# Deformable-convolution block 1: batches as the innermost loop, one contraction for eight pixel tiles

## What was changed

The loop of the first layer runs over four rounds of eight tiles: in a round, two tiles of each of the four batches. The values of a round are kept transposed in a buffer eight times as large. One contraction for a round (three chunks by four batches) has the weight as the stationary operand and 256 pixels as the moving one, and each batch writes its own 32 partitions of the result, so that it lies in the map's layout; the final transposes of the accumulator are gone, and there is one addition to the accumulator for a round. VectorE multiplies two banks with one instruction and frees them together. ScalarE makes three groups of hats; the fourth (two chunks) is made by VectorE as min(|d|,1)-1, with the sign of the weight rows that it meets flipped. The first half of the result goes through bias, relu, addition and statistics before the last round's contraction.

```diff
-GROUPS = ((0, 1), (2, 3), (4, 5), (6, 7, 8))
+GROUPS = ((0, 1), (2, 3), (4, 5, 6), (7, 8))
+ACT_GROUPS = len(GROUPS) - 1
...
+RCOLS = STEP * PT
...
-        VALT = sb("VALT", [CHUNK, NCHUNK * PT])
...
-        YACC = sb("YACC", [P, TILES_B * (B + 1) * C])
+        VALT = sb("VALT", [CHUNK, B, NCHUNK, RCOLS])
...
+        YACC = sb("YACC", [P, (ROUNDS + 1) * RCOLS])
...
+        PBD = [ctx.enter_context(nc.psum_tensor(f"PB{n}", [P, 512], f32)) for n in range(2)]
+        PBZ = ctx.enter_context(nc.psum_tensor("PBZ", [P, 4, 512], f32))
+        PBT = [ctx.enter_context(nc.psum_tensor(f"PB{n}", [P, 512], f32)) for n in range(6, 8)]
+        PB = PBD + [PBZ[:, n, :] for n in range(4)] + PBT
         D_BANK, Z_BANK, T_BANK, W_BANK = PB[0:2], PB[2:6], PB[6], PB[7]
...
-            def values(event):
+            def values(event, b, t):
                 act.wait_ge(S0["t_ready"], SEED + event + 1)
-                act.wait_ge(S0["w_ready"], SEED + event)
-                nc.scalar.copy(VALT[:, :], T_BANK[0:CHUNK, 0:NCHUNK * PT]).then_inc(S0["vt_done"], 1)
+                nc.scalar.copy(VALT[:, b, :, t * PT:(t + 1) * PT],
+                               T_BANK[0:CHUNK, 0:NCHUNK * PT].rearrange("p (q m) -> p q m", q=NCHUNK)
+                               ).then_inc(S0["vt_done"], 1)
...
-                    act.wait_ge(S0["hat_done"], SEED + fill0 * len(GROUPS) + len(GROUPS) - 1)
-                    column_hat(0, fill0, GROUPS[-1])
-                    with act.Fori(0, STEPS // 2) as i:
-                        for u in range(2):
-                            step = 2 * i + u
+                    with act.Fori(0, ROUNDS) as i:
+                        for b in range(B):
+                            u = b % 2
+                            step = B * i + b
                             nfill = act.snap(fill0 + step + 1)
                             used = done0 + step * 12
                             absolute(1 - u, nfill, used, (0, 1))
                             row_absolute(nfill)
+                            act.wait_ge(S0["hat_done"], nfill * ACT_GROUPS + SEED)
                             column_hat(1 - u, nfill, GROUPS[0])
-                            values(event0 + step * STEP)
+                            values(event0 + step * STEP, (b - 1) % B, 1)
                             absolute(1 - u, nfill, used, (2, 3))
                             row_hat(nfill)
                             absolute(1 - u, nfill, used, (4,))
                             column_hat(1 - u, nfill, GROUPS[1])
                             absolute(1 - u, nfill, used, (5, 6))
                             column_hat(1 - u, nfill, GROUPS[2])
-                            values(event0 + step * STEP + 1)
+                            if b == 0:
+                                act.wait_ge(S0["w_ready"], round0 + i + (SEED + 1))
+                            values(event0 + step * STEP + 1, b, 0)
                             absolute(1 - u, nfill, used, (7, 8))
-                            column_hat(1 - u, nfill, GROUPS[3])
-                    values(event0 + TILES)
+                    act.wait_ge(S0["y_done"], round0 + (SEED + ROUNDS))
+                    nc.scalar.activation(RES[:, 0:512], YACC[:, RCOLS:RCOLS + 512], ACT.Relu,
+                                         bias=BIAS[:, 0:1]).then_inc(S0["half_made"], 1)
+                    values(event0 + TILES, B - 1, 1)
...
-            for j in range(2):
-                act.wait_ge(s["res_mm"], j + 1)
-                nc.scalar.activation(RES[:, j * 512:(j + 1) * 512], D_BANK[j][:, :], ACT.Relu,
-                                     bias=BIAS[:, 0:1]).then_inc(s["x_done"], 1)
+            act.wait_ge(s["y_zero"], 2)
+            nc.scalar.activation(RES[:, 512:HW], YACC[:, RCOLS + 512:], ACT.Relu, bias=BIAS[:, 0:1]).then_inc(s["x_done"], 1)
+            nc.scalar.copy(X[:, 0:512], RES[:, 0:512]).then_inc(s["half_added"], 1)
...
+                for flipped in (WT0[SIGN_FROM:2 * SIGN_FROM, NCHUNK - 1, :], WT0[2 * SIGN_FROM:, NCHUNK - 1, :]):
+                    link(nc.vector.tensor_scalar(flipped, flipped, -1.0, None, ALU.mult))
...
+                    hat = hat_fill(parity)[:, CHUNKS[GROUPS[-1][0]][0]:]
+                    dve.wait_ge(s["abs_done"], (fill + 1) * len(CHUNKS) + SEED)
+                    nc.vector.tensor_scalar(hat, hat, 1.0, 1.0, ALU.min, ALU.subtract).then_inc(s["hat_last"], 1)
+                def tile_step(parity, t, n0, event, tiles, fill):
                     dve.wait_ge(s["val_ready"], SEED + tiles * HALVES)
-                    for half in range(HALVES):
-                        for ky in range(K):
-                            k = half * K + ky
-                            dve.wait_ge(s["z_ready"], SEED + n0 + k + 1)
-                            z = Z_BANK[(t * 6 + k) % 4][:, 0:BANK_COLS]
-                            prod = PROD[:, half, ky * BANK_COLS:(ky + 1) * BANK_COLS]
-                            rowh = ROWH[:, parity, 0:STEP * NREL * w]
-                            rowh = rowh.rearrange("p (t h m w) -> p t h m w", t=STEP, h=HALVES, w=w)[
-                                :, t, half, ky * nb:(ky + 1) * nb, :]
-                            ins = nc.vector.tensor_tensor(
-                                prod.rearrange("p (m r w) -> p m r w", m=nb, w=w),
-                                z.rearrange("p (m r w) -> p m r w", m=nb, w=w),
-                                rowh.unsqueeze(2).to_broadcast([P, nb, CG, w]), ALU.mult)
-                            ins.then_inc(s["z_free"], 1)
+                    rowh = ROWH[:, parity, 0:STEP * NREL * w].rearrange("p (t n) -> p t n", t=STEP)[:, t, :]
+                    prod = PROD[:, :, :].rearrange("p h n -> p (h n)")
+                    for k in range(0, HALVES * K, 2):
+                        dve.wait_ge(s["z_ready"], SEED + n0 + k + 2)
+                        bank = (t * 6 + k) % 4
+                        nc.vector.tensor_tensor(
+                            prod[:, k * BANK_COLS:(k + 2) * BANK_COLS].rearrange("p (k m r w) -> p k m r w", k=2, m=nb, w=w),
+                            PBZ[:, bank:bank + 2, 0:BANK_COLS].rearrange("p k (m r w) -> p k m r w", m=nb, w=w),
+                            rowh[:, k * nb * w:(k + 2) * nb * w].rearrange("p (k m w) -> p k m w", k=2, m=nb
+                                                                           ).unsqueeze(3).to_broadcast([P, 2, nb, CG, w]),
+                            ALU.mult).then_inc(s["z_free"], 2)
+                        if k == 0 and t == 0:
+                            last_hats(parity, fill)
...
-                def add_result(event, e, tpar):
-                    dve.wait_ge(s["w_ready"], SEED + event + 1)
-                    y = YACC[:, bass.ds(e * C, C)]
-                    nc.vector.tensor_tensor(y, W_BANK[:, tpar * C:(tpar + 1) * C], y,
-                                            ALU.add).then_inc(s["y_done"], 1)
+                def add_result(turn, i):
+                    dve.wait_ge(s["w_ready"], turn + (SEED + 1))
+                    y = YACC[:, bass.ds(i * RCOLS, RCOLS)]
+                    nc.vector.tensor_tensor(y, W_BANK[:, 0:RCOLS], y, ALU.add).then_inc(s["y_done"], 1)
...
                     first_hats(fill0, v * len(GROUPS[1:-1]))
-                    with dve.Fori(0, B) as b:
-                        with dve.Fori(0, STEPS // (2 * B)) as i:
-                            for u in range(2):
-                                sub = 2 * i + u
-                                step = dve.snap(b * (STEPS // B) + sub)
-                                for t in range(STEP):
-                                    tile = step * STEP + t
-                                    dve.wait_ge(s["row_ready"], SEED + (fill0 + step) * STEP + t + 1)
-                                    tile_step(u, t, n00 + tile * 6, event0 + tile, tile0 + tile)
-                                    add_result(event0 + tile, (sub * STEP + t) * (B + 1) + b, t)
+                    round0 = dve.snap(v * (ROUNDS + 1))
+                    with dve.Fori(0, ROUNDS) as i:
+                        for b in range(B):
+                            step = dve.snap(i * B + b)
+                            for t in range(STEP):
+                                tile = step * STEP + t
+                                dve.wait_ge(s["row_ready"], SEED + (fill0 + step) * STEP + t + 1)
+                                tile_step(b % 2, t, n00 + tile * 6, event0 + tile, tile0 + tile, fill0 + step)
+                                if b == 0 and t == 1:
+                                    add_result(round0 + i, i)
+                    dve.wait_ge(s["half_made"], v + 1)
+                    nc.vector.tensor_tensor(RES[:, 0:512], RES[:, 0:512], X[:, 0:512], ALU.add).then_inc(s["half_added"], 1)
+                    dve.wait_ge(s["half_added"], v + 1)
+                    statistics(0, RES)
                     dve.wait_ge(s["val_ready"], SEED + (tile0 + TILES) * HALVES)
```

(147 more changed lines are left out.)

9 lines of the change are left out of this document (4 added, 5 removed).

## What the kernel has to compute

```python
val = _bilinear(fg, py, px) * mask[:, :, :, None]        # [b, g, tap, c, h, w]
out = jnp.einsum('bgtchw,goct->bgohw', val, wr) + dcn_b.reshape(1, G, CG, 1, 1)
feat_align = jax.nn.relu(out.reshape(B_, OUT_NC, H_, W_))
return feat_align + feat_arm
...
x = x + _L0_conv_ref(_gn(x), ...)     # then three more layers, each behind _gn of the new x
```

## Where the time went without the edit

| what | value |
|---|---|
| median of 3 runs | 526.12 us (525.15 to 526.14) |
| the profiled execution | 525.8 us, span 524.0 us |
| TensorE matmul / weight load busy | 447.1 us (85%) / 399.1 us (76%) |
| VectorE busy | 445.9 us (85%) |
| ScalarE busy | 407.0 us (78%) |
| GpSimd busy | 271.6 us (52%) |
| chain that ended last | TensorE 67%, VectorE 15%; products 29%, distances 6%, contractions 4%, value transposes 3% of the span |
| mean granted TensorE clock | 0.941; 0.5 in the slice of 288 to 301 us, 0.9 from 118 to 275 us |

### Its profile

How to read it: one execution, slowest core, us unless ns; L and a number is a source line. 1 busy time by engine, 2 the same in 40 slices (tenths; PEclk the granted TensorE clock), 3 DMA queues, 4 the chain that set the end, 5 groups by cost and what they waited for, 6 DMA issues and landing times.

```text
span 524.0 us, 11541 instructions
## 1 busy us (share of the span) xinstructions
PE 447.1 (85%) x3371; PEld 399.1 (76%) x3371; DVE 445.9 (85%) x719; ACT 407.0 (78%) x546; POOL 271.6 (52%) x191
## 2 busy tenths in 40 slices
PE   1695999999999999999993588999973379999993
PEld 0682899999999999999992156999970026899993
DVE  4897588999998889889996865999999877599997
ACT  5586899999999999999994597787756278787770
POOL 6144665666666666666669100667770000267773
PEclk9997899999999999999997599999995769999998
DMA  4500000000000000000000000000000000000001
GB/s 138 122 3 1 1 2 1 0 0 0 0 0 0 0 0 0 0 0 0 0 0 0 1 0 1 2 0 0 1 0 0 0 2 1 1 1 0 1 0 41
DMA packets 3504, 4.17 MB, mean 8 GB/s; under 512 B 1769, under 2 KB 2732, under 8 KB 3482
## 3 DMA queue, kind: packets, MB, share of 16 engines
q1 hardware_dynamic: 2956, 3.41, 2.4%
q10 hardware_dynamic: 528, 0.52, 0.3%
HBM read 2.36 MB, written 0.52 MB: 6 GB/s over the span
## 4 chain that ended last, share of the span: by engine, by line
PE 67%; DVE 15%; issue 9%; ACT 5%; POOL 2%; DMA 1%; DVEq 1%; POOLq 0%; ACTq 0%
PE PB L1215 29%; PE PB L1321 14%; PE PB L1199 6%; PE PB L1303 5%; PE PB L1230 4%; PE PB L1287 4%; DVE XR L763 3%; PE PB L1222 3%; DVE ROWH L1032 2%; PE PB L1385 1%; DVE ROWD L968 1%; ACT RELMSK L679 1%; DVE PROD L1032 1%; DVE BST L740 1%; PE PB L1168 1%
## 5 line engine op out<-in xcount | busy, mean ns | idle before, releaser
L1215 PE MATMUL PB<-ARENA,HAT 128*128 x1152 | 181.5, 300 | 0.3 <-issue 0.3
L1215 PEld LDWEIGHTS PB<-ARENA,HAT 128*128 128x128 f32 x1152 | 161.5, 190 | 3.1 <-issue 0.9
L816 DVE TENSOR_TENSOR PROD<-PB,ROWH 128x480 f32<-128x480 f32 x192 | 117.8, 652 | 22.9 <-PE PB L1215 19.8
L1321 PE MATMUL PB<-ARENA,HAT 128*128 x1152 | 130.8, 276 | 2.7 <-ACT ARENA L669 2.5
L1321 PEld LDWEIGHTS PB<-ARENA,HAT 128*128 128x128 f32 x1152 | 129.4, 192 | 4.7 <-issue 4.1
L662 ACT ACTIVATE HAT<-ROWH,PCONST 32x1152 f32<-32x1152 f32 x72 | 90.2, 1252 | 10.3 <-PE PB L1321 9.4
L522 ACT ACTIVATE HAT<-PB 128x512 f32<-128x512 f32 x153 | 85.4, 598 | 12.3 <-PE PB L1199 11.7
L397 POOL TENSOR_TENSOR PROD<-PROD 128x720 f32<-128x720 f32 x32 | 53.7, 1678 | 59.4 <-DVE PROD L816 59.4
L530 ACT ACTIVATE HAT<-HAT,PCONST 128x1024 f32<-128x1024 f32 x66 | 82.9, 1256 | 0.5
L828 DVE TENSOR_REDUCE VAL<-PROD 128x144 f32<-128x1440 f32 x64 | 78.8, 1273 | 4.8 <-DVE PROD L816 1.5
L1199 PE MATMUL PB<-ARENA,SELB 110*128 (+1 forms) x306 | 60.1, 280 | 5.0 <-ACT HAT L522 2.9
(11 more groups left out here) (153 smaller groups left out, 599.6 us busy)
## 6 DMA issues: line engine op xcount, KB each, us to landing
X<-in_x SPq DMA_DIRECT2D x1, 512.0 KB, 4.0
ARENA<-PROD SPq DMA_DIRECT2D x4, 128.0 KB, 2.9
out<-RES SPq DMA_DIRECT2D x1, 512.0 KB, 2.6
ROWD<-in_selb SPq DMA_DIRECT2D x1, 495.0 KB
TOGEN<-in_togen SPq DMA_DIRECT2D x1, 288.0 KB
WR<-in_wr SPq DMA_DIRECT2D x2, 144.0 KB, 2.3
ARENA<-RES ACTq DMA_DIRECT2D x2, 128.0 KB, 3.2
ARENA<-RES SPq DMA_DIRECT2D x2, 128.0 KB, 3.5
```

The source lines that it names most:

```text
L816: ins = nc.vector.tensor_tensor(prod.rearrange("p (m r w) -> p m r w", m=nb, w=w), z.rearrange("p (m r w) -> p m r w", m=nb, w=w), rowh.un ...
L1215: ins = nc.tensor.matmul(o, lhs, rhs, start=True, stop=True)
L1321: ins = nc.tensor.matmul(Z_BANK[j * 2 + k][:, (t - a) * R_COLS:(t - a + 1) * R_COLS].rearrange("p (y o) -> p y o", y=R_WIN), HATR[:, parit ...
```

## A guess before measuring

TensorE was taken to pace the tile loop, VectorE close behind. A tile 0.3 us shorter gives 10 us over 32 tiles; with the tail the sum is 11.5 us, so 514.6 us; predicted 515, 8 in 10 between 509 and 523.

## Timing with the edit

The edit cost 5.8% of the run time.

| | before | after |
|---|---|---|
| median | 526.05 us (4 runs, 525.15 to 526.14) | 555.99 us (4 runs, 555.35 to 556.22) |
| ratio, 95% interval | 1 | 1.0575 (1.0562 to 1.0588) |
| span of the profiled execution | 524.0 us | 554.3 us |
| first value transpose of the tile loop | 57.0 us | 59.8 us |
| from it to the last one, 32 tiles | 222.2 us | 250.2 us |

The change made the kernel 29.9 us slower. Of the 30.3 us between the two spans the tile loop has 28.0, the stretch ahead of it 2.8, and the end of the layer gives back 0.5. The tile loop had been the place of the expected gain.

A forecast was written before the change was run, and what follows sets the result against it.

The forecast's parts named there:

- that TensorE sets the pace in the tile loop, and a tile shrinks with its work, to 6.6 us: Tile loop: TensorE's work alone sets 6.92 us a tile; the change brings 6.6 us, saving 10 us over 32 tiles.
- The contraction's own price: TensorE in the tile loop: 1.3 us for eight tiles, or 0.16 us a tile in place of 0.59.
- Pairing the multiplies: VectorE in the tile loop: saves the fixed part of three instructions, about 0.2 us a tile.
- VectorE's hats: Last hats, 1024 columns a step, add about 0.35 us a tile to VectorE, which stays near 6.3 us.
- A way to the other side: Bank 4's product waiting for VectorE's hats, plus paired release, stops TensorE 1.3 us a step beyond the gain: 528 us; slower 0.13.
- The end of the layer: Tail: about 3 us leave the path; a longer contraction at lower clock and a wider add give back 1.5 us.

## Afterwards

### Why the prediction was wrong

It forecast 515 us by adding up each engine's work per tile. The kernel took 556 us. The main cause: in the changed kernel the tile loop does not run at the pace of the busiest engine but at that of a ring of dependent steps between TensorE and VectorE (value transposes, the last three product groups, the last multiply, the two reductions), and the change lengthened what lies in the ring while it shortened what does not. Tiles went from 6.89 to an average of 7.78 us, eight of them from 55.2 to 62.2 us: 28 of the 30 us. With the last joined multiply alone split in two again, the kernel took 540.23 us.

- **The step that failed: that TensorE sets the pace in the tile loop, and a tile shrinks with its work, to 6.6 us.** The chain of waits before showed TensorE alone, with no gap, and that was true; but the ring was just as long. Timeline of before (start us, us, engine line op; L1222 is the value transposes, L816 the last multiply, L828 the reductions):

```profile
203.45 0.49 PE L1222 MATMUL PB<-IDENT,VAL 128*96 128x128 f32 x3
...
206.87 0.66 DVE L816 TENSOR_TENSOR PROD<-PB,ROWH 128x480 f32<-128x480 f32 x1 [0.16 <-PE PB L1215]
...
207.66 2.46 DVE L828 TENSOR_REDUCE VAL<-PROD 128x144 f32<-128x1440 f32 x2
...
210.26 0.53 PE L1222 MATMUL PB<-IDENT,VAL 128*96 128x128 f32 x3
```

  The ring is 0.49 (transposes) + 2.90 (distances and products) + 0.03 + 0.66 (last multiply) + 0.13 + 2.46 (reductions) + 0.14 = 6.81 us. The last term is from the end of the reductions (210.12) to the next transposes; it was 0.14 to 0.25 us in five tiles, and 0.12 in the changed kernel, where TensorE stands waiting for the reductions. So the ring had no more than 0.02 to 0.13 us of room. Two limits of nearly the same length stood side by side, and the chain names only one. With VectorE's two changes undone and only the contraction for eight tiles left, a tile still took 6.85 us, TensorE idled for 3.5 of 60 us, and the kernel took 530.14 us, against 525.25 before; about 3 of these 4.9 us are the zero fill below.
- **The contraction's own price was nearly right, its worth was not.** About 1.3 us for eight tiles was forecast and 1.50 measured, against 0.59 for one before. The saving of 0.4 us a tile shows only where the ring is opened: in the kernel of 530.14 us, with the transposes moved behind one more product group and no work removed, the time fell to 523.21 us. And concentrated in one place the contraction is not free: once in eight tiles, the tile with it took 7.91 instead of 6.85 us.
- **Pairing the multiplies saves VectorE work, as forecast, and costs the loop 0.5 us a tile.** Three of 1.16 us replace six that took 3.7 us, so 0.2 us a tile is saved. But the multiply that follows the last product is now 1.17 us long instead of 0.67, since bank 4 waits for bank 5. With the last pair alone split the kernel took 540.23 us: 15.8 of the 29.9 us. The first two pairs cost the loop nothing: a tile without VectorE's hats took 6.85 us with them joined and with all six multiplies apart.
- **VectorE's hats were sized right (0.69 us measured, 0.7 forecast a step) and put on the wrong account.** They counted as work of an engine with room. They stand between its first pair and the products for bank 4, so the first of each two tiles takes 8.0 instead of 7.4 us. With the hats back on ScalarE the kernel took 546.81 us, 9.2 us less.
- **A way to the other side was named, with a part of the mechanism, and given 13%.** It said that hats behind the first pair and the paired release could stop TensorE, 1.3 us for two tiles beyond the gain, 528 us. The hats did so, for 9.2 us. The paired release was hidden: with the transposes moved in the changed kernel it showed as a second ring of 7.31 us a tile, and the kernel still took 554.85 us. What cost most, the length of the last joined multiply in the ring, was not named. The sum was wrong too: 16 times 1.3 us are 20.8, which on top of the forecast of 514.6 gives 535 us, not 528. Measured were 15.4 us for two tiles against 13.8 before, 1.7 us more, and no gain to set against it.
- **The end of the layer was mis-sized.** 1.5 us were forecast; from the last transposes to the end of the span 0.5 us was won. The last contraction took 2.79 us at a granted clock of 0.52, against 1.50 at 1.00 in the loop. What the other parts of the new end cost and gave was not taken apart.
- **Left out altogether: the zero fill of the larger buffer.** GpSimd's fill (2.71 us) held up casts of VectorE on the way to the loop. With the fills moved to where GpSimd waits anyway the kernel took 552.69 us, 3.3 us less.

The three parts measured one by one are 15.8, 9.2 and 3.3 us, 28.3 of the 29.9. The kernel before took between 525.25 and 526.05 us beside the different runs, so each part is uncertain by up to 0.8 us. The traces count more closely: over the 32 tiles, 28.0 us longer than before, the split gave back 16.0, the hats on ScalarE 9.3 and both together 25.3. The 2.7 us that remain there are 0.7 us for eight tiles and fit the long contraction (1.06 us more in one tile, 0.04 less in the others), which was not tried alone.

The Trainium skill, "Perfetto Trace Analysis", section "Identifying the Most-Contended Engine", says to improve the engine with the highest occupancy first, and to judge TensorE's room by the busy share of its weight loads beside the rate of its arithmetic. Before, TensorE led by matmuls (60.00 of 60 us) and by weight loads (57.60, with ScalarE at 55.55). Still, the relief of TensorE by itself gave nothing, as the 530.14 us show. The same page, section "Optimizing Scalar/DVE Operations", says that grouping small operations can improve throughput if the engine is saturated, and: "If Scalar/Vector aren't saturated, but are causing bubbles on other engines, breaking up instructions may allow work to be completed sooner." The trace agrees with this last sentence: VectorE was busy for 48.78 of 60 us, TensorE waited for it, and splitting the last pair took 15.8 us off.

### What to carry to other kernels

Before work is taken off the engine that looks full, write down the ring of a loop: what the next iteration waits for, followed round until it meets itself, with the duration of each step. Compare its length with the work sums; where they are level, taking work off the engine alone wins nothing. A cheap thing to try is to move a wait further back in the order of the engine that waits: it gave 6.9 us here where no second ring lay behind the first, and 1.1 us where one did. Joining instructions cost nothing here where their inputs were early (the first two pairs); the last one before a hand-over should stay small.

### What the runs showed of the hardware

Casts and fills got in each other's way although they share no data. Two 128x128 casts of VectorE began at about 11.6 and 12.5 us in each kernel, while GpSimd worked through an operation and then a row of fills without a break, and both ended just behind the last fill of the row, however long it was. With the two long fills moved away the last fill ended at 13.75 us, and the casts at 13.83 and 13.89 (2.19 and 1.33 us). Before, the fill ended at 14.75 and the casts at 14.84 and 14.91 (3.28 and 2.42 us). In the changed kernel the fill ended at 17.44 and the casts at 17.52 and 17.58 (5.87 and 5.01 us). So the second cast was long because it stood behind the first. The 128x1024 pass for the hats took 0.68 us in the loop, where GpSimd is idle at that time, and 2.31 us in its first instance at 60.3 us, beside a GpSimd operation that ran from 59.4 to 62.1 us. The Trainium skill, "SBUF — State Buffer", section "Who interferes with whom", states that copies, casts and `tensor_scalar` in a 2-port mode contend with GpSimd for one pair of ports, that whoever issues first has it for the whole instruction, and that the other is blocked. These traces agree that the one stands while the other runs. In the order they differ from the page: by the times of the profile, fills that started after the first cast (12.51 us and later, against 11.65) went ahead of it.

Four matmuls side by side, each with its own 32 columns of the array, ran together: 24 records with 256 columns (12 matmuls of two passes) took 1.50 us at the granted clock of 1.00, 0.25 us for four records, which is 0.49 ns a column of a matmul. The products, which take the whole array one after another, took 0.82 us for three matmuls with 160 columns, 1.7 ns a column. The same 24 records took 2.79 us at the end of the layer, where the granted clock was 0.52 (the level of 1.2 GHz); TensorE had idled for 4.0 us shortly before.
